# Tile initialising moved to the end of routing, roots moved to ScalarE, second-choice rows sent five batches ahead

## What was changed

- `init` leaves attend. A new `init_last` at the end of project does the same sixteen transfers on two queues: SyncE's takes experts 0 to 3 of the second-choice list, then of the first-choice list, ScalarE's experts 4 to 7. Both wait for `last_made`, which VectorE sets with `k.last_tile`; the second instruction on `k.last_tile` moves up to directly behind the first.
- The power on GpSimd at the start of attend (L1015) goes. ScalarE takes a square root at the end of project instead, and VectorE improves it by one Newton step (`roots`, five linked instructions) in the step of batch 3.
- Second-choice rows go out LEAD = 5 batches before first-choice rows instead of 2; their ring grows from 4 to 6. The prologues of SyncE and VectorE are reordered: `weights(0, SN)` comes first on VectorE.

```diff
+        def init_last(eng, j, experts_):
+            list_d, unused, inited = ((k.rows_a_dram, k.unused_a, k.a_inited), (k.rows_b_dram, k.unused_b, k.b_inited))[j]
+            tiles_d = list_d[:, :].rearrange("(t p h) c -> t p (h c)", p=P, h=2)
+            for e in experts_:
+                t = eng.value_load(k.last_tile[:, j, e:e + 1], min_val=0, max_val=LT - 1)
+                eng.dma_start(tiles_d[ds(t, 1), :, :].rearrange("t p c -> (t p) c"),
+                              unused[:, :, :].rearrange("p h c -> p (h c)")).then_inc(inited, 16)
...
             sp.wait_ge(idx_loaded, 64)
+            sp.wait_ge(last_made, 1)
+            init_last(sp, 1, range(0, E // 2))
+            init_last(sp, 0, range(0, E // 2))
...
-            v.tensor_scalar(k.last_tile[:, :, :], ends[0:1, :, :], 1.0 / TILE, -1.0, ALU.mult, ALU.add)
+            chain(v.tensor_scalar(k.last_tile[:, :, :], ends[0:1, :, :], 1.0 / TILE, -1.0, ALU.mult, ALU.add))
+            v.tensor_scalar(k.last_tile[:, :, :], k.last_tile[:, :, :], 0, None, ALU.max).then_inc(last_made, 1)
...
-            v.tensor_scalar(k.last_tile[:, :, :], k.last_tile[:, :, :], 0, None, ALU.max)
...
             copy_sums(QB - 1)
+            act.wait_ge(rad_made, 2)
+            act.activation(k.root[:, :, SN:NT], k.rad[:, :, SN:NT], ACT.Sqrt)
+            act.wait_ge(last_made, 1)
+            init_last(act, 1, range(E // 2, E))
+            init_last(act, 0, range(E // 2, E))
...
-    RX, RA, RB = 4, 5, 4
+    RX, RA, RB, LEAD = 4, 5, 6, 5
...
             load_idx(first.plus(1))
-            for n in range(2):
-                load_x(first.plus(n))
+            load_x(first)
+            load_b(first)
+            load_b(first.plus(1))
+            load_x(first.plus(1))
+            load_b(first.plus(2))
+            load_idx(first.plus(2))
+            for n in range(3, RB):
                 load_b(first.plus(n))
-            init(1, k.rows_b_dram, k.unused_b, k.b_inited)
-            load_idx(first.plus(2))
             for n in range(2):
                 load_a(first.plus(n))
-            init(0, k.rows_a_dram, k.unused_a, k.a_inited)
             load_idx(first.plus(3))
...
                     load_x(b.plus(2))
-                    load_b(b.plus(2))
                     load_a(b.plus(2))
+                if b.n > 0 and b.plus(LEAD).exists:
+                    load_b(b.plus(LEAD))
...
-            g.tensor_tensor(k.root[:, :, SN:NT], k.rad[:, :, SN:NT], k.pow_half[...], ALU.pow).then_inc(root_made, 1)
             g.wait_ge(k.b_inited, 16 * (E + 1))
             def step(b):
-                if b.n == 2:
+                if b.n == LEAD:
                     g.wait_ge(k.a_inited, 16 * (E + 1))
                 scatter_b(b)
-                if b.plus(-2).exists:
-                    scatter_a(b.plus(-2))
+                if b.plus(-LEAD).exists:
+                    scatter_a(b.plus(-LEAD))
...
+            def roots():
+                own = slice(SN, NT)
+                tile_link(v.tensor_scalar(u[:, :, own], k.root[:, :, own], TINY, None, ALU.max))
+                tile_link(v.reciprocal(u[:, :, own], u[:, :, own]))
+                tile_link(v.tensor_tensor(u[:, :, own], u[:, :, own], k.rad[:, :, own], ALU.mult))
+                tile_link(v.tensor_tensor(u[:, :, own], u[:, :, own], k.root[:, :, own], ALU.add))
+                tile_link(v.tensor_scalar(k.root[:, :, own], u[:, :, own], 0.5, None, ALU.mult))
+
+            weights(0, SN)
+            v.wait_ge(weights_made, 1)
+            meta_b(first)
+            meta_b(first.plus(1))
             for j in range(2):
                 select(first.plus(j), 0)
                 select(first.plus(j), 1)
             mask_q(first)
-            weights(0, SN)
-            v.wait_ge(weights_made, 1)
-            for n in range(2):
+            for n in range(2, RB):
                 meta_b(first.plus(n))
...
                 if b.n == 3:
-                    v.wait_ge(root_made, 1)
+                    roots()
                     weights(SN, NT)
...
-                if b.plus(2).exists:
-                    meta_b(b.plus(2))
+                if b.n > 0 and b.plus(LEAD).exists:
+                    meta_b(b.plus(LEAD))
```

More of the change, by code:

```diff
@@ L57 @@
 BIG = 1e30
+TINY = 1e-30
 G0 = 2 * D
@@ L352, in project @@
         (shift_made, squared, summed, qn_tposed, qn_copied, topped, idx_stored, idx_loaded, idx_tposed, measured, chosen, ranked,
-         place_links, rad_links, rad_made, root_made) = (s.sem(n) for n in (
+         place_links, rad_links, rad_made, root_made, last_made) = (s.sem(n) for n in (
             "shift_made", "squared", "summed", "qn_tposed", "qn_copied", "topped", "idx_stored", "idx_loaded", "idx_tposed", "measured", "chosen",
-            "ranked", "place_links", "rad_links", "rad_made", "root_made"))
+            "ranked", "place_links", "rad_links", "rad_made", "root_made", "last_made"))
         block = stack.enter_context(nc.Block())
@@ L895, in attend @@
          p_copied, valued, o_masked, o_turned, sel_made, placed, at_copied, out_made, based, back_made,
-         inverted, a_meta, b_meta, root_made, weights_made, tables_made, tile_links, apart_made, back_too) = (s.sem(n) for n in (
+         inverted, a_meta, b_meta, weights_made, tables_made, tile_links, apart_made, back_too) = (s.sem(n) for n in (
             "pick_made", "q_gathered", "q_masked", "scored", "maxed",
             "exped", "p_tposed", "p_copied", "valued", "o_masked", "o_turned", "sel_made", "placed", "at_copied",
-            "out_made", "based", "back_made", "inverted", "a_meta", "b_meta", "root_made", "weights_made", "tables_made", "tile_links", "apart_made",
+            "out_made", "based", "back_made", "inverted", "a_meta", "b_meta", "weights_made", "tables_made", "tile_links", "apart_made",
             "back_too"))
@@ L951, in load_b @@
                              ).then_inc(b_loaded[i], 16)
-            def init(j, list_d, unused, inited):
-                tiles_d = list_d[:, :].rearrange("(t p h) c -> t p (h c)", p=P, h=2)
-                for e in range(E):
-                    t = sp.value_load(k.last_tile[:, j, e:e + 1], min_val=0, max_val=LT - 1)
-                    sp.dma_start(tiles_d[ds(t, 1), :, :].rearrange("t p c -> (t p) c"),
-                                 unused[:, :, :].rearrange("p h c -> p (h c)")).then_inc(inited, 16)
             def init_partial(e):
@@ L1013, in scatter_b @@
                                          ).then_inc(b_sent[i], 16)
-            g.tensor_tensor(k.root[:, :, SN:NT], k.rad[:, :, SN:NT], k.pow_half[:, 0:2 * (NT - SN)].rearrange("p (s n) -> p s n", s=2),
-                            ALU.pow).then_inc(root_made, 1)
             g.wait_ge(k.b_inited, 16 * (E + 1))
             def step(b):
-                if b.n == 2:
+                if b.n == LEAD:
                     g.wait_ge(k.a_inited, 16 * (E + 1))
                 scatter_b(b)
-                if b.plus(-2).exists:
-                    scatter_a(b.plus(-2))
+                if b.plus(-LEAD).exists:
+                    scatter_a(b.plus(-LEAD))
             batches(step)
-            scatter_a(last_batch.plus(-1))
-            scatter_a(last_batch)
+            for n in range(B - LEAD, B):
+                scatter_a(first.plus(n))
             for i in range(RA):
@@ L1175, in step @@
                     tables()
-                if b.plus(2).n == SN // TC:
+                if b.plus(LEAD).n == SN // TC:
                     v.wait_ge(weights_made, 2)
-                if b.plus(2).exists:
-                    meta_b(b.plus(2))
+                if b.n > 0 and b.plus(LEAD).exists:
+                    meta_b(b.plus(LEAD))
             batches(step)
```

## Where the time went without the edit

| | |
|---|---|
| median of 3 runs | 666.66 us (665.77 to 668.87) |
| the profiled execution, its own time | 670.47 us |
| its span, first to last instruction | 668.7 us, mean granted TensorE clock 0.915 |
| busy: PE, DVE, ACT, POOL | 541.6, 463.4, 459.1, 411.9 us |
| attend, first load to last row sent | 155.15 to 361.97 us |

### Profiler output for the unedited kernel

The page is one execution under the profiler, slowest core; times in us unless marked ns, Lnnn a source line. Parts: engine busy times, 40 slices in busy tenths (PEclk is TensorE's granted clock), DMA queues, the critical chain, the costliest instruction groups (busy, mean ns, idle before and its releaser), DMA issues. The chain is left out here.

```text
span 668.7 us, 15986 instructions
## 1 busy us (share of the span) xinstructions
PE 541.6 (81%) x4770; PEld 427.3 (64%) x4770; DVE 463.4 (69%) x1484; ACT 459.1 (69%) x1226; POOL 411.9 (62%) x441
## 2 busy tenths in 40 slices
PE   1599899613578899999882799999999997989991
PEld 0244344202356566666661699999898996989991
DVE  3344667885166777777761398998898886878882
ACT  0499788501366788888881578877787975768880
POOL 4456767685245677777773056776567375666664
PEclk9999989855777899999996699999999999999996
DMA  1279977303756678878874265457547255454550
GB/s 53 69 233 281 330 227 220 100 3 114 217 154 197 159 177 200 207 192 187 195 233 171 86 178 161 125 182 234 167 108 251 81 174 169 157 157 140 172 158 12
DMA packets 103843, 110.82 MB, mean 166 GB/s; under 512 B 13133, under 2 KB 87056, under 8 KB 103754
## 3 DMA queue, kind: packets, MB, share of 16 engines
q1 hardware_dynamic: 93642, 88.64, 48.2%
q0 software_dynamic: 10112, 21.14, 8.9%
HBM read 68.02 MB, written 43.53 MB: 167 GB/s over the span
## 5 line engine op out<-in xcount | busy, mean ns | idle before, releaser
L1555 ACT ACTIVATE experts_h<-experts_ps_h,slots_w 128x256 f32<-128x256 f32 x312 | 129.5, 466 | 52.6 <-PE experts_ps_h L1496 29.5
L1476 POOL DMA_INDIRECT partial_scratch<-experts_y_rows,experts_dest x78 | 90.5, 1160 | 69.2 <-DVE experts_y_rows L1601 42.6
L1472 POOL DMA_INDIRECT out<-experts_y_rows,experts_dest x78 | 88.6, 1136 | 52.0 <-DVE experts_y_rows L1601 26.6
L1580 DVE TENSOR_TENSOR experts_h_lo<-experts_h,experts_h_hi 128x512 fp32r<-128x512 f32 x156 | 101.2, 684 | 8.0 <-ACT experts_h_hi L1560 8.0
L1494 PE MATMUL experts_ps_h<-experts_x_hi,slots_w 128*128 128x256 f32 x312 | 96.2, 308 | 7.4 <-issue 4.2
L1560 ACT ACTIVATE experts_h_hi<-experts_h 128x512 fp32r<-128x512 f32 x156 | 98.7, 632 | 4.9
L1494 PE MATMUL experts_ps_y<-experts_h_hi,slots_w 128*128 128x256 f32 x312 | 95.1, 305 | 2.9 <-DVE experts_h_lo L1580 2.7
L1208 ACT ACTIVATE attend_probs<-attend_ps_s,attend_minus_max 108x256 f32<-108x256 f32 x128 | 59.8, 478 | 50.0 <-DVE attend_minus_max L1064 48.8
L1496 PE MATMUL experts_ps_h<-experts_x_hi,slots_w 128*128 128x256 f32 x312 | 89.6, 287 | 0.0
L1495 PE MATMUL experts_ps_h<-experts_x_lo,slots_w 128*128 128x256 f32 x312 | 89.5, 287 | 0.0
L1496 PE MATMUL experts_ps_y<-experts_h_hi,slots_w 128*128 128x256 f32 x312 | 87.9, 282 | 0.0
(11 more groups left out here) (205 smaller groups left out, 1301.7 us busy)
## 6 DMA issues: line engine op xcount, KB each, us to landing
experts_rows<-rows_a_scratch SPq DMA_DIRECT2D x39, 258.0 KB, 2.8
slots_w<-w_scratch SPq DMA_DIRECT2D x18, 516.0 KB, 5.1
slots_w<-w_scratch SPq DMA_DIRECT2D x18, 512.0 KB
w_scratch<-project_w_split SPq DMA_DIRECT2D x16, 512.0 KB, 4.4
attend_idx_row<-idx_scratch SPq DMA_DIRECT2D x32, 216.0 KB
experts_rows<-rows_b_scratch SPq DMA_DIRECT2D x39, 130.0 KB, 2.4
experts_partial<-partial_scratch SPq DMA_DIRECT2D x39, 128.0 KB, 2.3
early_x_in<-in_L_attn_x SPq DMA_DIRECT2D x16, 256.0 KB, 3.3
```

Source lines behind the costliest of these rows:

```text
L1472: g.indirect_dma_start(out=out_d, out_offset=bass.IndirectOffsetOnAxis(ap=dest[:, r, h_:h_ + 1], axis=0), in_=y_rows[:, r, h_, :], in_offs ...
L1476: g.indirect_dma_start(out=k.partial_dram[:, :], out_offset=bass.IndirectOffsetOnAxis(ap=dest[:, r, h_:h_ + 1], axis=0), in_=y_rows[:, r, ...
L1555: last = act.activation(h[:, i, c, :], ps_h[i][:, c, :], ACT.Gelu, bias=bias[:, n, c:c + 1])
L1580: v.tensor_tensor(h_lo[:, i, part, :], h[:, i, part, :], h_hi[:, i, part, :].bitcast(F32), ALU.subtract).then_inc(h_made, 1)
```

## Timing with the edit

Faster: a run takes 0.72% less time than it did.

The changed kernel takes 660.9 us, the median of 20 runs (655.0 to 664.9), beside 666.47 us for 20 runs of the kernel before. The ratio is 0.9928 (the quotient of the two medians is 0.9916), with an interval of 0.9907 to 0.9949: faster by 5.6 us, where 7.7 were forecast. Ratios leave out the few runs that lie over 1.5% above the fastest of their kernel, while medians are over all runs; where that matters, both are given. Its profiled execution took 663.1 us of its own time, span 661.3, granted clock 0.919 (before 670.47, 668.7 and 0.915).

A forecast was written before the change was run, and what follows sets the result against it. The loop of ScalarE and TensorE was taken as the bound, 5.25 us a batch. Terms 11.2 - 0.4 - 2.0 - 1.3 - 1.5 + 1.7 = 7.7 us gave 659.0 us from the median of 666.66; range 653 to 665.5.

The forecast's parts named there:

- the block's end: End of project: the sixteen transfers, eight on each of two queues, delay the first index load of attend, -0.4 us.
- The waits for indices: Start of attend: VectorE's waits for the indices of batches 2 and 3 go, 3.3 and 7.9 us, together +11.2 us.
- The loads behind first-choice data: Start of attend: index loads of batches 0 and 1 are slowed by first-choice tiles still moving, -2.0 us.
- The exponential's table: Batch 0 of attend: ScalarE's reload at the first exponential, behind the wait for the maxima, is on the path, -1.3 us.
- The Newton step: Batch 3's step in attend: five linked VectorE instructions ahead of the maxima, all on the path, -1.5 us, ends 0.5 and 3.
- The first step: Attend, first to second `base`: with TensorE busy when batch 0 ends, 6.96 us should become 5.25 us, +1.7 us.
- The first weights: Start of attend: moved ahead of the masks, they fall into VectorE's idle 3.99 us and cost nothing.
- GpSimd follows: Attend: GpSimd's scatters wait on others and don't set the pace, 5.06 us a batch against the loop's 5.25 us.
- more is gained: Rival, start of attend: initial data lands in time and the clock is up within batch 0, 12.1 us gained, 654.6 us; chance 0.18.
- two queues would be no faster: Rival, end of project: the data rate limits the sixteen transfers, 17.4 us whoever issues; gain 1.0 us, 665.7 us; chance 0.12.
- ScalarE issues slowly: Rival, end of project: ScalarE's eight transfers hold the block; at 2.7 us each 5.2 us slower, 671.9 us; chance 0.07.
- the clock stays down: Rival, first batches of attend: TensorE stays at 1.2 GHz through three steps of 6.96 us; gain 2.6 us, 664.1 us; chance 0.13.

The follow-up runs named there:

- the last experiment: Changed kernel with Newton step, second weights and tile tables in nine pieces, four first-choice transfers kept in project, four behind batch 3's index load: 645.43 us, ratio 0.9673.

## Afterwards

### Why the prediction was right, and where its steps were wrong

The time (660.9 beside 659.0), the sign and the range held. In part that is luck. The profiled execution took 663.1 us where 662.8 was forecast, but 2.6 us of its gain lie in the experts stage, which the change doesn't touch; the measured parts sum to 4.8 us, not 7.7, and in this sum the block's end (1.6 us worse than forecast) and the table (1.3 us better) nearly cancel. The parts are also those of one pair of executions: in the changed kernel's second profile the way from the first load of attend to the first load of experts took 199.0 us instead of 204.9. By its steps:

**The waits for indices, +11.2: right.** From first mask to first `base` 10.9 us were gained. The table term was to be taken from this same stretch and was not, so the two waits alone were forecast 0.3 too high. That the size came out so close is luck too: this stretch holds the low clock of batch 0, and in the four other profiles with the same start it is 15.85 to 17.55 us long, which would be 13.0 to 14.7 us gained. The mechanism is the part that holds: with the transfers back, both waits are back.

**The block's end, -0.4: mis-sized, -2.0.** The direction, the queue and the two rates were right; each small part was late. The first transfer was issued at 147.43, not 146.65 (in the program a register load stands ahead of it, which the profile doesn't show); the eight took 9.1 us instead of 8.7, as 0.81 us lie between the two fours; and from the last issue to the first load it was 0.6 us instead of 0.2. Together these are the 1.6 us. What the step should have asked is how many transfers VectorE's last work can cover; the last experiment gives six.

**The loads behind first-choice data, -2.0: right,** -2.3. In the executions with eight of these transfers in project a load took 5.33 to 6.53 us to its mask, with at most four of them 3.33 to 3.89.

**The exponential's table, -1.3: wrong, 0.** I put the load at the first exponential, behind the wait for the maxima, because the earlier trace rows has it directly ahead of the gelu, behind ScalarE's wait. At the gelu it is still so after the change (368.14, behind a wait of 16.90 us). But the loads for the root and for the exponential ran ahead of the wait, where ScalarE is idle. In the kernel the gelu has two waits ahead of it, the root and the exponential one each; whether that decides the place was not tested. The Trainium skill ("ScalarE: Activation LUTs", What ACT_TABLE_LOAD costs) puts a switch at about 2.66 us, the load and a drain. The measured load of 1.28 us agrees with its figure for the load, but the switch took nothing from the path here: three kernels have the same 5.18 us from mask to exponential. At the gelu it took 369.44 - 368.14 = 1.30 us, with no room for a drain between the load and the gelu. Its rule did not decide against this part; the Newton step did.

**The Newton step, -1.5: right in this pair,** -1.3, but too small by the experiment: with the power in its place steps 3 and 4 are 2.4 us shorter. Its five instructions take 1.46 us, as forecast. That TensorE falls to the lower clock behind it had been named as the far end of this term (3). With the low clock's share of the second step, and the same again at the tables, the two bursts cost 5.35 + 4.26 = 9.6 us over steps of 5.25; the kernel before had 7.3 of these already. Cutting them gave 6.2 us in one group and 8.75 in another.

**The first step, +1.7: right,** +1.75, and the clock was up before the first `base`.

**The first weights, nothing: right.** From the first mask to the first maxima are 4.46 us before (158.87 to 163.33) and after (163.10 to 167.56).

**GpSimd follows, the lead is worth nothing, the power costs nothing: right,** shown by the lead of two and by the power put back.

**Not in the sum:** steps 7 and 31 became longer by 1.9 us together. Step 7 is 6.98, 5.25, 6.99 and 6.23 us in four executions with the same tables ahead of it, and so goes with when the clock rises again; the last step of 4.57 us is in a stretch at 0.50. Why the last step sees the low clock more often than before is open.

**The rivals.** That more is gained fell in this pair: both losses of the transfers came, and larger than forecast. That two queues would be no faster fell: the sixteen were issued in 9.1 us, not 17.4. The Trainium skill ("DMA: Bandwidth & Descriptors", Issuing engines are not separate DMA queues) says that a second issuer saves issue time alone; the trace agrees, for issue was what they cost, and the data they leave behind shows in the 2.3 us of the index load. That ScalarE issues slowly fell by its 0.88 and 1.03 us. That the clock stays down is half true: batch 0 ran at 1.2 GHz almost throughout, but step 1 did not.

**The signs.** The signs of being right came, except that attend's last row was sent at 356.8 and not near 354. But three of the signs of being wrong came too: a first load after 157 (157.12), a first mask after 163 (163.10), and steps of 7 us beyond the first. The first two are the block's end and the slower index loads. The third could not tell right from wrong, since the kernel before had such steps as well (7.55, 6.99 and 7.78 us at steps 3, 4 and 6).

### What to carry to other kernels

When sixteen transfers move under another engine's work, count how many of them that work covers, from the first issue and with the register loads: here six a queue were free, and the seventh and eighth cost 2 us of block and 2 us of a load behind them. A queue passes its delay to the next small load behind it; cutting the transfers up moved the wait from batches 2 and 3 to 4 and then, in one of three profiles, to 5; with four of them left in project none was left. And an engine that isn't the bound can still cost twice its time: 3 us of VectorE's work in one piece ahead of TensorE's next input cost 3.6 us and then another 1.7 at the lower clock, and the same instructions in pieces at an idle place cost nothing that the steps show (5.08 to 5.31 us each).

### What was not expected of the hardware

ScalarE issued transfers with a register address at 0.88 to 1.03 us, SyncE at 0.97 to 1.10, side by side. The table load of 1.28 us ran ahead of the wait of the instruction that needs it at the root and at the exponential, and behind it at the gelu. And from the first mask to the first `base` the same work took 15.84 to 15.85 us in three executions, 17.2 to 17.6 in six, and 18.77 and 19.61 in one each: the granted clock of these stretches shows the rise to 2.4 GHz at different places, so that a start some 2 us earlier can be lost again before the first batch is done.
